# Another order for the last units between attention and experts in a decoder kernel

## What was changed

The lists of all four engines are put in another order; no step is added or dropped, but the stretch of idle matmuls keep_clock has 8 in place of 10. The maxima, reciprocals and normalisations of units 14 and 15 stand earlier, and so do p_lo, o_lo, p_hi and o_hi of the last pieces. logits(0) stands later on PE; choose_begin(0) and choose_end(0) on DVE stand behind o_lo(16), route_exp(0) on ACT behind o_hi(16), turn_weights(0) on PE behind output(16). On POOL norm(5) stands ahead of gate_up_low(1). On ACT gate_up_high(2) stands behind job("rows3", 1). On DVE down_low(0) moves from ahead of unit 14's p_lo to behind job("rows3", 1) of the second sequence, and down_low(1) behind choose_begin(1).

```diff
@@ -443,8 +443,7 @@
                 normalise(8), item_norm(8), norm(3), normalise(9), item_norm(9), normalise(10), item_norm(10), item_norm(11), normalise(11)
                 item_norm(12), item_norm(13)
                 normalise(12), item_norm(14), gate_up_low(0), item_norm(15), spread_rows(0), normalise(13), norm(4), router_low()
-                spread_rows(1), normalise(14), spread_rows(2), normalise(15), spread_rows(3)
-                normalise(16), gate_up_low(1), norm(5)
+                normalise(14), spread_rows(1), normalise(15), normalise(16), spread_rows(2), spread_rows(3), norm(5), gate_up_low(1)
 
                 for d in range(2, DUOS):
                     gate_up_low(d)
@@ -570,11 +569,9 @@
                 p_hi(10), turned(10), o_hi(9), squares(12), squares(13), gate_up_high(0), turned(11)
                 p_hi(11), o_hi(10), exp(12), squares(14), o_hi(11), turned(12), squares(15), router_high()
                 p_hi(12), turned(13), exp(13), turned(14), down_high(0), turned(15)
-                p_hi(13), exp(14), o_hi(12), job("rows3", 0), exp(15)
-                p_hi(14), o_hi(13), route_exp(0), o_hi(14), weights_out(0)
-                p_hi(15)
-                p_hi(16), gate_up_high(1), o_hi(15), o_hi(16), down_high(1), gate_up_high(2)
-                job("rows3", 1), down_high(2), route_exp(1), down_high(3)
+                p_hi(13), exp(14), o_hi(12), exp(15), job("rows3", 0)
+                p_hi(14), o_hi(13), p_hi(15), p_hi(16), o_hi(14), o_hi(15), o_hi(16), gate_up_high(1), route_exp(0), down_high(1), weights_out(0)
+                job("rows3", 1), gate_up_high(2), route_exp(1), down_high(2), down_high(3)
                 nc.scalar.preload_act_table(ACT.Silu)
                 silu(0), gate_up_high(3), silu(1), weights_out(1), gate_up_high(4), silu(2)
                 for m in due(LAG):
@@ -809,12 +806,11 @@
                 p_lo(9), o_lo(8), sums(10), sums(11), scale(10), scale(11), invert(11)
                 p_lo(10), o_lo(9), sums(12), sums(13), scale(12), row_max(12)
                 p_lo(11), o_lo(10), scale(13), invert(12), sums(14), o_lo(11), scale(14), row_max(13), sums(15)
-                p_lo(12), invert(13), scale(15), add(2), stats(4), row_max(14), moments(4)
-                p_lo(13), rows(4), down_low(0), invert(14), row_max(15), job("rows3", 0), o_lo(12), choose_begin(0)
-                p_lo(14), invert(15), choose_end(0), o_lo(13), o_lo(14)
-                p_lo(15)
-                p_lo(16), o_lo(15), o_lo(16), stats(5), moments(5), rows(5), take_last(), down_low(1), job("rows3", 1)
-                choose_begin(1), down_low(2), choose_end(1), down_low(3), product(0), product(1)
+                p_lo(12), invert(13), scale(15), row_max(14), add(2), stats(4), moments(4)
+                p_lo(13), row_max(15), invert(14), rows(4), o_lo(12), invert(15)
+                p_lo(14), job("rows3", 0), o_lo(13), p_lo(15), p_lo(16), o_lo(14), o_lo(15), o_lo(16)
+                choose_begin(0), choose_end(0), stats(5), moments(5), rows(5), take_last(), job("rows3", 1), down_low(0)
+                choose_begin(1), down_low(1), choose_end(1), down_low(2), down_low(3), product(0), product(1)
                 for m in due(LAG):
                     weigh(m)
                 product(2)
@@ -1154,10 +1150,10 @@
                 turn(10), turn_item(10), item(12), item(13), turn_item(11)
                 turn(11), values(10), scores(12), output(9), turn_item(12), item(14), values(11), item(15), turn_item(13)
                 turn(12), scores(13), output(10), turn_item(14), output(11), scores(14), turn_item(15)
-                turn(13), values(12), scores(15), turn_rows("rows3", 0), residual(), logits(0)
-                turn(14), values(13), output(12), values(14), turn_weights(0)
-                turn(15)
-                turn(16), output(13), values(15), values(16), output(14), output(15), output(16), keep_clock(10, s_ps[1]), turn_rows("rows3", 1)
+                turn(13), scores(15), values(12), turn_rows("rows3", 0), residual()
+                turn(14), values(13), output(12), logits(0), values(14)
+                turn(15), turn(16), output(13), values(15), values(16), output(14), output(15), output(16), turn_weights(0)
+                keep_clock(8, s_ps[1]), turn_rows("rows3", 1)
                 logits(1), gates(0), ups(0), gates(1), ups(1), turn_weights(1), gates(2), ups(2), share(0)
 
                 for i in range(LAG, DUOS + 1):
```

## The computation

```python
x = x + attn(layernorm(x))          # 16 heads, 4 key heads, causal, keys masked by a learned bias
x = x + xattn(layernorm(x), ctx)    # 16 heads, RMS-normed queries and keys, softmax, values, Wo
h = layernorm(x)
logits = h @ router_w.T             # 64 experts
top_vals, top_idx = top_k(softmax(logits), 8)
comb = scatter(top_idx, top_vals / top_vals.sum(-1))
for e in range(64):
    out += (silu(h @ gate[e].T) * (h @ up[e].T)) @ down[e].T * comb[:, e]
out += sigmoid(h @ shared_expert_gate_w.T) * shared_ffn(h)
x = x + out
```

## The kernel as it stood

| | |
|---|---|
| median of 3 runs | 228.63 us (227.85 to 231.64) |
| time of the profiled execution | 230.87 us |
| its span on the slowest core (core 2) | 229.1 us; the other cores 223.4 to 225.8 us |
| mean granted TensorE clock | core 2 0.948, the others 0.977 to 0.992 |
| busy: PE, DVE, ACT, POOL | 216.7 us (95%), 150.2 (66%), 136.4 (60%), 112.5 (49%) |
| chain that ended last, by engine | PE 81%, DVE 8%, DMA 5% |

### Its profile

How to read it: one execution, slowest core, us unless ns; L and a number is a source line. 1 busy time by engine, 2 the same in 40 slices (tenths; PEclk the granted TensorE clock), 3 DMA queues, 4 the chain that set the end, 5 groups by cost and what they waited for, 6 DMA issues and landing times.

```text
span 229.1 us, 4192 instructions; the slowest of 8 cores (223.4 to 229.1 us)
## 1 busy us (share of the span) xinstructions
PE 216.7 (95%) x1519; PEld 203.8 (89%) x1519; DVE 150.2 (66%) x293; ACT 136.4 (60%) x312; POOL 112.5 (49%) x98
## 2 busy tenths in 40 slices
PE   3799799999999999999999979989999999999995
PEld 3699699998899988898898968989999999999993
DVE  2366240479989888689886786482667676654653
ACT  2456753266878967577887775365564754556430
POOL 0469781433417251355446844628444564765600
PEclk9999755599999999999999988999999999999999
DMA  6987865163620007000000039955145551000001
GB/s 159 285 271 194 286 212 183 36 206 130 196 82 0 0 14 276 0 3 1 0 3 1 1 100 310 383 182 214 55 142 177 171 202 47 4 0 0 3 0 46
DMA packets 7492, 26.20 MB, mean 114 GB/s; under 512 B 1072, under 2 KB 1968, under 8 KB 7472
## 3 DMA queue, kind: packets, MB, share of 16 engines
q1 hardware_dynamic: 7184, 25.83, 34.5%
q10 hardware_dynamic: 288, 0.11, 0.3%
HBM read 25.67 MB, written 0.26 MB: 113 GB/s over the span
## 4 chain that ended last, share of the span: by engine, by line
PE 81%; DVE 8%; DMA 5%; ACT 2%; POOL 1%; issue 1%; SPq 0%; DVEq 0%
PE bank L93 21%; PE bank L95 19%; PE bank L94 19%; DMA s_stage<-attn 5%; PE bank L959 4%; PE bank L903 3%; PE bank L1043 3%; PE bank L973 3%; PE bank L932 3%; PE bank L1101 2%; PE bank L922 2%; DVE s_nmax L648 1%; DVE s_cwqL L619 1%; DVE s_probs L644 1%; POOL s_wqL L393 1%
## 5 line engine op out<-in xcount | busy, mean ns | idle before, releaser
L400 POOL TENSOR_TENSOR s_probs<-s_probs,s_rinv 128x512 f32<-128x512 f32 (+1 forms) x17 | 17.0, 1001 | 23.7 <-DVE s_rinv L652 23.7
L406 POOL TENSOR_TENSOR s_item_rstd<-s_item_var,s_neghalf 128x4 f32<-128x4 f32 x16 | 16.3, 1018 | 17.2 <-DVE s_item_var L679 16.8
L733 DVE TENSOR_TENSOR s_act<-bank,s_silu 128x512 f32<-128x512 f32 x16 | 11.1, 691 | 18.2 <-PE bank L95 18.2
L548 ACT ACTIVATE s_innerH<-bank 128x512 fp32r<-128x512 f32 x16 | 9.5, 596 | 15.5 <-DVE bank L743 15.4
L93 PE MATMUL bank<-s_wdnH,s_innerL 128*128 128x256 f32 x64 | 18.2, 284 | 0.0
L94 PE MATMUL bank<-s_wdnL,s_innerH 128*128 128x256 f32 x64 | 18.1, 283 | 0.0
L95 PE MATMUL bank<-s_wdnH,s_innerH 128*128 128x256 f32 x64 | 18.1, 283 | 0.0
L467 ACT ACTIVATE s_q<-bank 128x512 f32<-128x512 f32 x16 | 9.5, 596 | 13.4 <-PE bank L95 9.0
L416 POOL TENSOR_TENSOR s_wgu3L<-s_raw,s_wgu3H 128x512 fp32r<-128x512 f32 x8 | 11.2, 1424 | 11.2 <-ACT s_wgu3H L517 11.2
L541 ACT ACTIVATE s_silu<-bank 128x512 f32<-128x512 f32 x16 | 9.5, 596 | 10.7 <-PE bank L95 10.7
L726 DVE TENSOR_TENSOR s_wdnL<-s_raw,s_wdnH 128x512 fp32r<-128x512 f32 x16 | 14.2, 888 | 2.5 <-ACT s_wdnH L524 2.4
(11 more groups left out here) (233 smaller groups left out, 838.9 us busy)
## 6 DMA issues: line engine op xcount, KB each, us to landing
s_raw<-experts SPq DMA_DIRECT2D x16, 768.0 KB, 6.0
s_stage<-attn SPq DMA_DIRECT2D x17, 512.0 KB, 5.0
s_stage<-fold SPq DMA_DIRECT2D x8, 384.0 KB, 3.3
s_X<-x SPq DMA_DIRECT2D x1, 256.0 KB, 3.6
s_stage<-ctx SPq DMA_DIRECT2D x1, 256.0 KB, 4.0
s_raw<-shared SPq DMA_DIRECT2D x1, 256.0 KB, 2.8
out<-s_X SPq DMA_DIRECT2D x2, 128.0 KB, 1.8
s_router<-router SPq DMA_DIRECT2D x1, 66.0 KB, 3.6
```

Source lines behind the costliest of these rows:

```text
L400: nc.gpsimd.tensor_tensor(probs, probs, unit_slot("rinv", u)[:, heads_of(i)].unsqueeze(2).to_broadcast(list(probs.shape)), ALU.mult).then_ ...
L406: nc.gpsimd.tensor_tensor(item_slot("item_rstd", r), item_slot("item_var", r), s["neghalf"][:], ALU.pow).then_inc(sem["item_rstd_ready"], 1)
L733: nc.vector.tensor_tensor(s["act"][:, d % ACT_RING, :], up_ps[d % 2][:], s["silu"][:, d % PAIRED, :], ALU.mult).then_inc(sem["act_ready"], 1)
```

## Measured

The edit cost 4.6% of the run time.

The changed kernel takes 238.73 us (median of 4 runs, 238.40 to 239.45), the kernel before 230.13 us with the runs made beside it: slower, ratio 1.0455 with a 95% interval of 1.0378 to 1.0531. The profiled execution took 238.40 us (before 230.87); its slowest core, core 6, has a span of 236.6 us, the other cores 226.2 to 235.3 us. Ratios and their intervals leave out executions in which one die ran over 1% longer than the other at a lower granted clock, or that took over 1.5% more than the fastest, so they are not quotients of the medians, and this profiled execution is one of those left out.

A forecast was written before the change was run, and what follows sets the result against it. It took TensorE to bound the stretch; attention ending earlier against the late load's stall left core 2 losing 3.3 us net, the others up to 4, and it predicted 232.8 us, range 230.4 to 235.6.

The forecast's parts named there:

- a late load: Third duo's load waits for the moved down_low(0), ending about 148.6 us; TensorE has nothing else for some 5 us.
- Earlier end of attention: Last units to second logits: logits come 1.5 to 2 us earlier, about 147.8 instead of 149.80 us on core 2.
- The landing of the loads: Late burst: duo 2 lands about 154.7 us, duo 3 near 157; silu(0) ends at 159.6 and gates(2) waits for it.
- The clock: After the stall: the idle stretch may lower the granted clock for a few us, costing up to 1.5 us more.
- Nothing is won back: After the stall: a duo takes TensorE about 4.5 us, a load about 2.6 us; loads catch up without regaining time.
- The way to the other side: Loads alone on the queue land in about 4 us, stall shrinks to some 2 us, attention pays: 228.4 us.

## Review

### Why the prediction was wrong

The prediction said slower, by a late load, and that cause was right; it gave 232.8 us with a range up to 235.6, and the kernel took 238.73 us. Two steps of it failed. It put the second load of the late burst 2.3 us behind the first, and this load came 3.95 us behind it. And it left the low clock behind the stall out of the sum, where it cost 2.31 us on the slowest core. On that core its sum was 2.0 us gained in attention and 5.3 us lost in the stall, 3.3 us net; the traces of the slowest cores show 1.91 us gained, and 7.15 and 2.31 us lost. How 3.3 to 4 us lead to 232.8 us is not told: added to the 228.63 us of the kernel before they give 231.9 to 232.6 us.

**The cause.** The experts are loaded in duos, four experts to a load. The third duo (duo 2) reuses duo 0's slot, so its load waits for down_low(0), the split of duo 0's down weights, and every later load stands behind it in one queue. The change moved that step (0.68 us before, 1.07 us in its new place) on VectorE from before the last units' work to behind the last layer norm: from 132.57 us to 147.52 us in the traces. The loads were then issued at 148.66 us in place of 133.3 us, and TensorE, out of work after the second duo, stood idle for 6.5 us. With this one step put back early and all else of the new order kept, the kernel took 228.54 us, 0.991 of the kernel before. With this step and the splits behind it late in the old order it took 237.22 us, 1.033 of the kernel before.

**Earlier end of attention, said to be 1.5 to 2 us: right where the clock had been low, a little high elsewhere.** From the scores of unit 14 to the second logits it took 19.5 us on every core. Before, it had taken 21.41 us on the slowest core and 21.7 us on two others, on all three with the granted clock at 0.50 for a part of the time between 130 and 139 us, and 20.7 us on the other five, where it was 1.00. That is a gain of 1.9 to 2.2 and of 1.2 us. It is real: the kernel with the split back early has it too.

**The landing of the loads, the step that failed first.** The issue was said to come at about 148.6 us (measured 148.66) and duo 2 to land at 154.7 (ScalarE took it up at 154.72). Duo 3 was put near 157 us; it came at 158.67. The sum put 2.3 us between the two, and called a load about 2.6 us long. The traces show that the first two loads of the burst are further apart: from the first to the second it was 3.95 us on this core, and 2.6 to 4.1 us over the cores, while the DMA moved 245 to 301 GB/s. Since 768 KB at 300 GB/s need 2.6 us, part of what moved in between belonged to later loads of the burst. ScalarE has both loads in its list ahead of the first silu (silu(0)), for which duo 2's projections wait, so the stretch from the second logits to duo 2's projections, 6.55 us before, took 13.70 us and not the 11.8 of the sum (147.8 to 159.6 us). Of these 1.9 us, 1.6 are the landing of duo 3.

The Trainium skill, "DMA: Bandwidth & Descriptors", section "Queues, rings and completion order", says that each DMA engine takes the descriptors of a ring in order while a copy is spread over up to 16 of them, and that completion is not first in, first out for an issuing engine. The 3.95 us between two landings agrees with a queue that overlaps its copies, though no run here shows which engine held which part.

**The clock, called possible and priced at up to 1.5 us: it fell on all eight cores and cost 1.5 to 2.3 us.** On the slowest core, after 6.5 us of idle time in two pieces, the granted clock was 0.50, the level of 1.2 GHz, through gates(2) and ups(2), duo 2's projections, whose matmuls then start every 0.21 us and not every 0.12 us. The 24 of them took 5.26 us where they had taken 2.95. On the other cores the idle time was 3.7 to 6.5 us. With idle matmuls in the stall the clock stayed at 1.00, these projections took 2.95 us, and the kernel 235.41 us. So the clock was a term of the sum and not a risk beside it. The Trainium skill, "TensorE: Matmul & The Clock Gate", section "What's actually happening", says that "the default state is throttled, and activity releases the throttle"; the fall during the idle stretch on the slowest core (0.71 in the 2 us from 156 us on, 0.50 after) and the rise only between 166 and 168 us, some 5 us after work had begun again, agree with it.

**The slowest core.** The landing time differs by core, and so does the stretch from the second logits to duo 2's projections: 10.87 to 13.70 us, 12.4 in the mean of the eight. The metric takes the slowest of eight. The sum's time of the first landing, 6.1 us, came from one core of the kernel before; the eight cores had 4.0 to 6.5 us, and that it fitted the slowest core (6.0 us) so well is luck. Nor is it the stall alone that makes this core the slowest: it came to the scores of unit 14 at 128.16 us, the others at 121.3 to 127.8 us.

**Nothing is won back, as said.** From the end of duo 2's projections to the end all cores took 69.8 to 70.1 us before and after. The DMA has idle slices again near the end, so the loads do catch up, but TensorE is busy for 90% or more in every slice from 29 to 39 and has no slack to give.

**The way to the other side, loads landing in about 4 us.** On two cores the first load did land in 4.0 and 4.1 us, but the first silu stood behind the second one, and even these cores took 11.2 and 11.1 us for the stretch. What could have shrunk the stall is another order of the lists: with the silus, products and the expert choice ahead of the load's first user, and the load as late as in the changed kernel, the kernel took 232.55 us and the stretch 9.45 us. Some 2.3 of the 2.9 us that it still lost there on the slowest core are the late load itself.

What stays open is why the landings of the same two loads differ by some microseconds from core to core, and how much of the 10.2 us between 238.73 and 228.54 us is the luck of the slowest core; the slowest core's terms sum to 9.5 us (7.15 + 2.31).

### What to carry to other kernels

Before moving a cheap step to a later place, look for what its semaphore releases besides the next step of its own chain: a step that frees the slot of the first load in a queue holds all loads. Price a late load by the landing of the last buffer that an in-order list needs ahead of the critical work, and add the low clock behind an idle stretch of a few microseconds: it fell on all eight cores after 3.7 to 6.5 us of idle time, and on five of eight after 2.65 to 3.34 us. And let a fixed list do first what needs no load.

### What the runs showed of the hardware

- The first load of a burst of 768 KB copies landed 4.0 to 6.5 us after its issue on the eight cores, the next one 2.6 to 4.1 us later; the median of the loads issued up to 155 us was 10.2 to 13.6 us.
- An idle stretch of 6.5 us, broken by one transpose, brought the granted clock to 0.50 on the slowest core, and the rise came only about 5 us after TensorE had full work again; the same 24 matmuls were slower on all eight cores (4.44 to 5.26 us against 2.95). Filled with idle matmuls the stretch stayed at 1.00, even with a gap of 1.42 us left in it. With one gap of 2.65 us, in the kernel with the silus first, it fell on four cores and stayed at 1.00 on three.
- The same step, the split of a down weight, took 0.68 us with GpSimd idle (132.57 us on core 2 before) and 1.07 us where GpSimd was splitting another weight at its start (147.52 us on core 6 after).
